# Adjacency attention with an MLP and two layer norms: b3 spread by a product, other warm-up products, y2 of group 0 ahead of group 3's leaky step

**Profiler page.** The page is one execution under the profiler, slowest core; times in us unless marked ns, Lnnn a source line. Parts: engine busy times, 40 slices in busy tenths (PEclk is TensorE's granted clock), DMA queues, the critical chain, the costliest instruction groups (busy, mean ns, idle before and its releaser), DMA issues. The chain is left out here.

```text
span 188.4 us, 4529 instructions
## 1 busy us (share of the span) xinstructions
PE 168.9 (90%) x1009; PEld 127.0 (67%) x1009; DVE 163.2 (87%) x1007; ACT 161.4 (86%) x619; POOL 139.7 (74%) x236
## 2 busy tenths in 40 slices
PE   2859899999999999999999999999999999999400
PEld 1345677778777777777877777877777777777200
DVE  1485479999999999999999999999999999877780
ACT  2355799999999999999999999999999999988621
POOL 4233566688888888888988888888888888984633
PEclk9978999999999999999999999999999999999955
DMA  4889996778777657667665666676735111131113
GB/s 109 217 199 213 207 221 174 187 221 217 210 214 196 193 158 208 188 165 192 169 171 168 189 189 186 197 195 186 207 117 167 56 56 36 37 100 61 56 56 111
DMA packets 70075, 30.12 MB, mean 160 GB/s; under 512 B 20000, under 2 KB 70048, under 8 KB 70048
## 3 DMA queue, kind: packets, MB, share of 16 engines
q1 hardware_dynamic: 68480, 29.31, 59.3%
q10 hardware_dynamic: 1568, 0.53, 1.2%
HBM read 21.43 MB, written 8.39 MB: 158 GB/s over the span
## 5 line engine op out<-in xcount | busy, mean ns | idle before, releaser
L243 POOL TENSOR_SCALAR o<-r,rstd,nmr 128x128 f32<-128x128 f32 x96 | 41.9, 452 | 7.8 <-DVE nmr L353 7.7
L614 PEld LDWEIGHTS sx_ps<-pT,x 128*128 128x128 f32 x256 | 34.2, 195 | 15.9 <-issue 15.8
L235 POOL TENSOR_TENSOR u<-x,b_bc 128x512 f32<-128x512 f32 x32 | 40.8, 1276 | 0.0
L229 POOL TENSOR_TENSOR score<-score,smax 128x256 f32<-128x256 f32 x32 | 19.6, 612 | 25.8 <-DVE smax L298 25.8
L639 PE MATMUL z_ps<-W3c,y 128*128 128x128 f32 x256 | 37.0, 288 | 1.7 <-ACT y L515 1.7
L361 DVE SCALAR_TENSOR_TENSOR z_ps<-z_ps,rstd,g_bc 128x128 f32<-128x128 f32 x128 | 36.2, 351 | 0.2
L523 ACT ACTIVATE sq_junk<-z_ps 128x128 f32<-128x128 f32 x128 | 33.6, 276 | 1.9 <-PE z_ps L639 1.6
L614 PE MATMUL sx_ps<-pT,x 128*128 128x128 f32 x256 | 34.7, 280 | 0.5 <-ACT pT L496 0.5
L639 PEld LDWEIGHTS z_ps<-W3c,y 128*128 128x128 f32 x256 | 31.0, 191 | 6.1 <-ACT y L515 1.8
L633 PEld LDWEIGHTS z_ps<-Wc,sx 128*128 128x128 f32 x256 | 33.6, 192 | 1.5 <-issue 0.3
L289 DVE CUSTOM_DVE_ANT_0 e_junk<-xe,own_ps 128x128 f32<-128x128 f32 x128 | 32.9, 280 | 1.1 <-DMA xe<-in_x 1.1
(11 more groups left out here) (65 smaller groups left out, 238.7 us busy)
## 6 DMA issues: line engine op xcount, KB each, us to landing
x<-in_x SPq DMA_DIRECT2D x32, 256.0 KB, 3.2
out<-o SPq DMA_DIRECT2D x32, 256.0 KB, 3.2
xe<-in_x SPq DMA_DIRECT2D x63, 128.0 KB, 3.4
adj<-in_adj SPq DMA_DIRECT2D x64, 64.0 KB, 2.9
W_sb<-in_L_gnn_W ACTq DMA_DIRECT2D x3, 64.0 KB, 3.2
xe<-in_x ACTq DMA_DIRECT2D x1, 128.0 KB, 3.0
W_sb<-in_L_gnn_W SPq DMA_DIRECT2D x1, 64.0 KB, 1.9
b_bc<-in_L_gnn_b ACTq DMA_DIRECT2D x1, 64.0 KB, 4.2
```

Source lines behind the costliest of these rows:

```text
L235: pool.tensor_tensor(u[g % 4][:, :, :], xt[g % RING][:, :, :], each_tile(b_bc), ALU.add).then_inc(u_made, 1)
L243: last = pool.tensor_scalar(o[g % RING][:, s, :], r[g % RING][:, s, :], rstd[(g + 1) % RING][:, 1, s:s + 1], nmr[g % RING][:, s:s + 1], op ...
L614: last = T.matmul(sx_ps[:, s * P:(s + 1) * P], xt[g % RING][:, s, :], pT[g % 2][:, s, :, :].rearrange("p t i -> p (t i)"), start=True, sto ...
```

**Starting point.**

| | us |
|---|---|
| median of three runs | 190.47 |
| profiled execution, own time | 190.18 |
| its span, first to last instruction | 188.4 |
| TensorE busy | 168.9 (90%) |
| VectorE busy | 163.2 (87%) |
| ScalarE busy | 161.4 (86%) |
| GpSimd busy | 139.7 (74%) |

**Reference program.**

```python
def ref(h, adj, W, a, ln_g, ln_b, W1, b1, W2, b2, W3, b3, k):      # k = 64
    Whc = (h @ W).reshape(B, C, k, Fd)
    e = leaky(squeeze(Whc @ a), 0.2)
    blocks = the 64x64 blocks on the diagonal of adj
    scores = softmax(blocks * e[..., :, None], axis=-1)
    out = einsum('bcij,bcjf->bcif', scores, Whc)
    y = leaky(out @ W1 + b1, 0.01)
    y = leaky(y @ W2 + b2, 0.01)
    y = y @ W3 + b3
    z = y + out
    z = layernorm(z) * ln_g + ln_b
    return z
x = layernorm(x + ref(x, adj, ...))        # x is 8 x 2048 x 128, adj 8 x 2048 x 2048, all float32
```

**Patch.** b3 is loaded as one row instead of a copy for every partition, and a product with a row of ones spreads it over the partitions in PSUM; the centring on ScalarE and the split on VectorE work in PSUM, and the split moves from after `e_half(1, ...)` to before `exp_sums(0)`. The second half of the first adjacency tile is issued by ScalarE's queue instead of SyncE's. W1 is issued after that and after b3; W2, b1 and b2 after `exponentials(0)`; ln_b and ln_g after `prob_copy(0)`. In the fill, ScalarE runs third_bias after WW1's product, third_weights after `prob_copy(1)`, `hidden_1(0)` ahead of `leaky_e(2)` and `hidden_2(0)` ahead of `leaky_e(3)`; the loop's order stays. The `keep_busy` counts go from 8, 2, 2 to 3, 1, 1 in new places and 16, 3, 3 in the old ones.

```diff
-        g_bc, b_bc, b3_bc = (sb(f"{n}_bc", [P, F]) for n in ("g", "b", "b3"))
+        g_bc, b_bc = (sb(f"{n}_bc", [P, F]) for n in ("g", "b"))
+        b3_row = sb("b3_row", [1, F])
...
+        WW1_ps, b3_ps = y2_ps[:, 0:F], y2_ps[:, F:2 * F]
+        b3c_ps, b3_rest, b3_rest2 = (y1_ps[:, F * i:F * (i + 1)] for i in range(3))
...
             def load_adj(g):
                 if real(g):
                     wait(sync, scaled, g - RING)
-                    for t in range(2):
+                    for t in halves_of(g):        # range(2 if g else 1)
...
-            def third_bias_parts():
+            def third_bias_high():
                 dve.wait_ge(b3c_made, 1)
-                then(V.tensor_copy(b3_hi[:, :], b3c[:, :]))
-                then(V.tensor_tensor(b3_rest[:, :], b3c[:, :], b3_hi[:, :], ALU.subtract))
-                then(V.tensor_copy(b3_mid[:, :], b3_rest[:, :]))
-                then(V.tensor_tensor(b3_rest2[:, :], b3_rest[:, :], b3_mid[:, :], ALU.subtract))
+                then(V.tensor_copy(b3_hi[:, :], b3c_ps))
+                then(V.tensor_tensor(b3_rest, b3c_ps, b3_hi[:, :], ALU.subtract))
+
+            def third_bias_low():
+                then(V.tensor_copy(b3_mid[:, :], b3_rest))
+                then(V.tensor_tensor(b3_rest2, b3_rest, b3_mid[:, :], ALU.subtract))
 
             def third_bias_rows():
-                V.tensor_copy(b3_rows[0:1, :], b3_hi[0:1, :]).then_inc(b3_made, 1)
-                V.tensor_copy(b3_rows[32:33, :], b3_mid[32:33, :]).then_inc(b3_made, 1)
+                V.tensor_copy(b3_rows[0:1, :], b3c_ps[0:1, :]).then_inc(b3_made, 1)
+                V.tensor_copy(b3_rows[32:33, :], b3_rest[32:33, :]).then_inc(b3_made, 1)
                 V.tensor_copy(b3_rows[64:65, :], b3_rest2[64:65, :]).then_inc(b3_made, 1)
...
             maxima(0)
+            third_bias_high()
+            third_bias_low()
             exp_sums(0)
             inverses(0)
             e_half(1, 0)
             e_half(1, 1)
-            third_bias_parts()
+            third_bias_rows()
             maxima(1)
-            third_bias_rows()
...
             act.dma_start(xe[0][BLK:P, 0:TG, :], half_rows_of(0, 1)).then_inc(xe_loaded[0], 16)
+            act.dma_start(at[0][BLK:P, :, :], blocks_of(0, 1)).then_inc(adj_loaded[0], 16)
+            act.preload_act_table_set("natural_log_exp_and_others")
+            act.dma_start(b3_row[:, :], b3.rearrange("(o f) -> o f", o=1)).then_inc(b3_loaded, 16)
             act.dma_start(W1_sb[:, :], W1[:, :]).then_inc(w1_loaded, 16)
-            act.preload_act_table_set("natural_log_exp_and_others")
-            act.dma_start(b3_bc[:, :], everywhere(b3)).then_inc(b3_loaded, 16)
-            for dst, src in ((W3_sb, W3), (W2_sb, W2), (b1_sb, column(b1)), (b2_sb, column(b2))):
-                act.dma_start(dst[:, :], src[:, :]).then_inc(w_loaded, 16)
+            act.dma_start(W3_sb[:, :], W3[:, :]).then_inc(w_loaded, 16)
...
             def third_bias():
-                act.wait_ge(b3_loaded, 16)
-                S.activation(b3_copy[:, :], b3_bc[:, :], ACT.Identity, accum_out=b3_sum[:, 0:1]).then_inc(b3_summed, 1)
+                act.wait_ge(ww1_done, 1)
+                S.activation(b3_copy[:, :], b3_ps, ACT.Identity, accum_out=b3_sum[:, 0:1]).then_inc(b3_summed, 1)
...
             leaky_e(0)
             third_bias()
+            S.activation(WW1[:, :], WW1_ps, ACT.Copy).then_inc(ww1_made, 1)
             exponentials(0)
-            act.wait_ge(ww1_done, 1)
-            S.activation(WW1[:, :], y2_ps[:, 0:F], ACT.Copy).then_inc(ww1_made, 1)
+            for dst, src in ((W2_sb, W2), (b1_sb, column(b1)), (b2_sb, column(b2))):
+                act.dma_start(dst[:, :], src[:, :]).then_inc(w_loaded, 16)
+            leaky_e(1)
+            prob_copy(0)
             for dst, src in ((b_bc, ln_b), (g_bc, ln_g)):
                 act.dma_start(dst[:, :], everywhere(src)).then_inc(b_loaded, 16)
-            leaky_e(1)
-            prob_copy(0)
-            act.wait_ge(w_loaded, 16 * 4)
-            third_weights()
             exponentials(1)
             sx_copy(0)
+            act.wait_ge(w_loaded, 16 * 4)
+            hidden_1(0)
             leaky_e(2)
-            hidden_1(0)
             prob_copy(1)
+            third_weights()
             exponentials(2)
+            hidden_2(0)
             leaky_e(3)
             for n in range(1, LAST):
-                hidden_2(n - 1)
                 normalised(n - 4)
...
                 root(n - 1)
+                hidden_2(n)
...
             pe.wait_ge(const_made, 4)
+            keep_busy(3)
             pe.wait_ge(wa_loaded, 32)
             T.transpose(sx_ps[:, 0:P], W_sb[:, :], ident[:, :]).then_inc(W_turned, 1)
+            keep_busy(1)
             pe.wait_ge(a_wide_made, 1)
             pe.wait_ge(WT_made, 1)
             T.matmul(wa_ps, a_wide[:, :], WT[:, :], start=True, stop=True).then_inc(wa_done, 1)
+            keep_busy(1)
+            pe.wait_ge(b3_loaded, 16)
+            T.matmul(b3_ps, ones_f[0:1, :], b3_row[0:1, :], start=True, stop=True)
             pe.wait_ge(w1_loaded, 16)
-            T.matmul(y2_ps[:, 0:F], WT[:, :], W1_sb[:, :], start=True, stop=True).then_inc(ww1_done, 1)
+            T.matmul(WW1_ps, WT[:, :], W1_sb[:, :], start=True, stop=True).then_inc(ww1_done, 1)
...
-            keep_busy(8)
+            keep_busy(16)
             turn(0)
-            keep_busy(2)
+            keep_busy(3)
             attend(0)
-            keep_busy(2)
+            keep_busy(3)
             pe.wait_ge(ww1_made, 1)
+            pe.wait_ge(b3_made, 3)
             layer_1(0)
             turn(1)
             pe.wait_ge(Wc_made, 1)
-            pe.wait_ge(b3_made, 3)
             z_of_sx(0)
```

More of the change, by code:

```diff
@@ L56, in program @@
         a_sb, b1_sb, b2_sb = (sb(f"{n}_sb", [P, 1]) for n in ("a", "b1", "b2"))
-        g_bc, b_bc, b3_bc = (sb(f"{n}_bc", [P, F]) for n in ("g", "b", "b3"))
+        g_bc, b_bc = (sb(f"{n}_bc", [P, F]) for n in ("g", "b"))
+        b3_row = sb("b3_row", [1, F])
         WT, WW1 = sb("WT", [P, F]), sb("WW1", [P, F])
         a_wide = sb("a_wide", [P, P])
-        Wc, W3c, b3c = sb("Wc", [P, F]), sb("W3c", [P, F]), sb("b3c", [P, F])
+        Wc, W3c = sb("Wc", [P, F]), sb("W3c", [P, F])
         wmean = sb("wmean", [P, 4])
@@ L67, in program @@
         b3_hi, b3_mid = (sb(f"b3_{n}", [P, F], bf16) for n in ("hi", "mid"))
-        b3_rest, b3_rest2 = sb("b3_rest", [P, F]), sb("b3_rest2", [P, F])
         b3_rows = sb("b3_rows", [P, F], bf16)
@@ L163, in _, with halves_of @@
         def _(sync):
+            def halves_of(g):
+                return range(2 if g else 1)
             def load_xe(g):
@@ L166, in load_xe @@
                     wait(sync, e_summed, g - RING)
-                    for t in range(2 if g else 1):
+                    for t in halves_of(g):
                         sync.dma_start(xe[g % RING][BLK * t:BLK * t + BLK, :, :],
@@ L477, in third_bias @@
                 act.wait_ge(b3_mean_made, 1)
-                S.activation(b3c[:, :], b3_copy[:, :], ACT.Identity, bias=b3_sum[:, 1:2]).then_inc(b3c_made, 1)
+                S.activation(b3c_ps, b3_copy[:, :], ACT.Identity, bias=b3_sum[:, 1:2]).then_inc(b3c_made, 1)
             def exponentials(g):
@@ L586, in _, with keep_busy @@
             T = nc.tensor
+            def keep_busy(products):
+                for _ in range(products):
+                    T.matmul(z_ps[2][:, :, :], ones[:, :], each_tile(ones), start=True, stop=True)
             pe.wait_ge(const_made, 4)
+            keep_busy(3)
             pe.wait_ge(wa_loaded, 32)
             T.transpose(sx_ps[:, 0:P], W_sb[:, :], ident[:, :]).then_inc(W_turned, 1)
+            keep_busy(1)
             pe.wait_ge(a_wide_made, 1)
@@ L592, in _ @@
             T.matmul(wa_ps, a_wide[:, :], WT[:, :], start=True, stop=True).then_inc(wa_done, 1)
+            keep_busy(1)
+            pe.wait_ge(b3_loaded, 16)
+            T.matmul(b3_ps, ones_f[0:1, :], b3_row[0:1, :], start=True, stop=True)
             pe.wait_ge(w1_loaded, 16)
-            T.matmul(y2_ps[:, 0:F], WT[:, :], W1_sb[:, :], start=True, stop=True).then_inc(ww1_done, 1)
-            def keep_busy(products):
-                for _ in range(products):
-                    T.matmul(z_ps[2][:, :, :], ones[:, :], each_tile(ones), start=True, stop=True)
+            T.matmul(WW1_ps, WT[:, :], W1_sb[:, :], start=True, stop=True).then_inc(ww1_done, 1)
             def turn(g):
```

**Forecast.** Only the fill could change the time: about 1.1 us earlier at the copy of sx plus 0.2 to 0.3 us from y2 moves the hand-over about 1.3 us, less a little for group 2's leaky step. Forecast 189.3 us, range 188.3 to 191.0.

**Effect.** New time over old: 1.0092, so slower.

| | before | after |
|---|---|---|
| median of six runs, us | 190.87 | 192.43 |
| lowest to highest, us | 190.04 to 191.40 | 191.39 to 192.96 |
| ratio to before, 95% interval | | 1.0092 (1.0066 to 1.0119) |
| profiled execution, own time, us | 190.18 | 191.39 |
| its span, us | 188.4 | 189.6 |

The changed kernel is slower by 0.9%, 1.6 to 1.8 us. One thing must be kept in mind: the profiled execution, at 191.39 us, is the quickest of the six. What its trace shows explains about 1.2 us of the loss; the rest is in runs of which other traces tell.

The account below looks back on a forecast made before the run.

Parts of the forecast that it names:

- The bound: Whole kernel: engines are busy nearly all the time from 30 us, so the change acts only in the fill, shifting the end equally.
- The hand-over to the loop: Start of group 0's last TensorE product, 20.29 us before; claimed to move about 1.3 us earlier, and the end with it.
- Group 2's leaky step, later, costs "a little": ScalarE in the fill: this step comes later, taking "a little", not sized, off the hand-over's gain of about 1.3 us.
- The adjacency tile: Group 0's wait in the fill, until 7.39 us before: issuing the second half beside the first brings it some 0.7 us earlier.
- Most of that is lost to the b3 split: Four VectorE steps ahead of the first sums: the turn moves only from 11.01 us to about 10.8, unless TensorE is late.
- The clock: TensorE at 12 to 13 us: warm-up products keep it high, so group 0's eight attention products take 1.0 us less.
- y2 of group 0 earlier: In the fill, moving it ahead of group 3's leaky step gives 0.2 to 0.3 us more.
- The way to the slower side: Sixteen products before the first turn take 6.3 us, turn at 13.3 us, end near 192 us; slower by over 1%: 0.06.

**Why the prediction was wrong.**

The changed kernel takes 192.43 us where 189.3 was forecast, with 191.0 as the upper end: slower by 0.9%, interval 0.7 to 1.2%, where a small gain was expected. The main cause is that the change ties the score chain of the first groups to TensorE's chain of group 0, by ScalarE's order, and at the same time makes TensorE's chain late, by sixteen warm-up products that wait behind a later W1 and, as it seems, by the b3 split. With the sixteen cut to ten the ratio to before fell from 1.0092 (1.0066 to 1.0119) to 1.0040 (1.0024 to 1.0057), and with ScalarE's steps around the first hidden layer of group 0 put in another order as well, to 0.9981 (0.9961 to 1.0002). So the products cost about 1.0 us (by the difference of two sessions' ratios) and the order about 1.1 us (within one session). Together that is a little more than the loss, since the kernel without both ends 0.4 us below before.

**The bound: only the fill can be changed, and its shift is carried to the end.** Right. The lag of 1.1 us at 25 us is 1.2 us at the end.

**The hand-over to the loop is the last product of TensorE for group 0, and the end moves as its start does.** This is the step that failed. That product came 0.19 us earlier (20.10 us instead of 20.29), and the kernel got slower. The loop starts with ScalarE's squares of group 0, and ScalarE runs them behind the exponential of group 3. Even in the kernel before the squares started at 21.78 us behind that exponential, while z had been complete since 21.42: the chain that I followed had 0.36 us of slack. The other runs from the leaky step of group 2 over its scores, shift, exponential and sums to the scores of group 3. It moved from 15.42 to 16.70 us at its head and from 21.37 to 22.48 at its foot. The start of the squares of group 0 goes with the time of the execution in the traces: 21.41 us and 189.80, 21.78 and 190.18, 22.89 and 191.39, 23.29 and 191.89, 24.03 and 192.36 (the warm-up products alone, before, the changed kernel, and that kernel with group 2's leaky step or with the split put back). In a later session they are 23.07 and 191.43 with ten products, and 21.39 and 190.16 with the other order too. TensorE's chain still counts where it ends last: with group 2's leaky step late alone the squares waited for it, at 23.58 us, and that execution took 192.94.

**Group 2's leaky step, later, costs "a little".** I saw it and gave it no size; the sum leaves it about 0.1 us. Behind hidden_1(0), ScalarE's step for the first hidden layer of group 0, it came 1.28 us later, and 1.11 us of that reach the squares in the profiled execution. Put late alone, in the kernel before, it cost 2.6 us (1.8 to 3.4), about 1.3 of them by its lag and the rest with TensorE, which then idled 2.24 us and ran its next products at the lower clock. Put back alone, in the changed kernel, it gave too little to be measured in the median of eight runs. In the trace the exponential of group 2 ran at 19.25 us though its scores were ready at 17.62: third_weights, moved behind the copy of group 1, took 0.98 us ahead of it, and hidden_1(0) was late itself, at 16.91 us, as the turn had stood behind the warm-up products. On the Trainium skill's page "TensorE: Matmul & The Clock Gate" (Architectural detail) ScalarE's queue is said to be strictly first in, first out; that trace agrees, with those 1.6 us of a ready exponential behind steps that it doesn't need.

**The adjacency tile comes about 0.7 us earlier.** Right in kind; the scores of group 0 started 1.17 us earlier, at 6.22 us.

**Most of that is lost to the b3 split, and the turn is at 10.8 us.** The loss was undersized: the turn was at 11.51 us in the profiled execution, later than the 11.01 of before. W1 was issued at 3.76 us instead of 1.92, its product ran at 7.25 instead of 5.17, ScalarE's b3 steps wait for that product now, and so VectorE's split ended at 10.09 us and the sums began at 10.13. They had begun at 9.63. With the split put back behind group 1's e sums the probabilities of group 0 were ready at 10.53 us instead of 11.45, 0.9 us earlier. And a late turn is paid for at the scores of group 2 too, since their leaky step now stands behind TensorE's first layer.

**The clock.** Right in the trace: the attention products took 1.13 us instead of 2.04. But at the copy of sx only 0.3 us of the 1.1 were left, after the late turn, and with the warm-up products alone in the kernel before the end moved by 0.4 us (0.0 to 0.8), not by 1.0, because the exponential of group 3 moved by no more than 0.38. Even those products don't seem to keep the clock up each time: four of that kernel's ten runs have a mean granted clock of 0.967 to 0.968 and are its four slowest, 190.19 us and more.

**y2 of group 0 earlier by 0.2 to 0.3 us.** It ran 0.18 us earlier, and that bought nothing by itself, as the squares waited for the other chain. It may have spared a loss: with the leaky step late and y2 left in its old place TensorE idled 2.24 us and the granted clock fell, and in the changed kernel, with y2 ahead of group 3's leaky step, it idled 1.01 us and the clock stayed up. No run has the change without this move, so that is argued and not shown.

**The way to the slower side: sixteen products at the slow pace hold the turn back.** This was a mechanism that did act, taken for an exception at 6%; but it acts on the time through hidden_1(0) and the scores of group 2, where the prediction had it delay the hand-over. In two traces with sixteen behind the late W1 they took 5.05 and 5.56 us, about 0.43 us apart at first and 0.22 after that, and the turn waited until 12.5 and 12.8 us. In the changed kernel's own trace they were 0.22 us apart from the start, in the quickest of six runs. So its profile understates what the products cost in its median. That the other five ran with the slow pace was not traced; it is inferred from the 1.0 us and the scatter that went with ten. The clock on record points the same way: the profiled execution has the lowest mean granted clock of the six, 0.973, the other five have 0.976 (191.89 us) to 0.979 (192.96 us), and the two traced executions with sixteen products at the slow pace have 0.977 and 0.978. The Trainium skill's page "TensorE: Matmul & The Clock Gate" (What's actually happening) says that one kernel can show 6, 11 or 14 slow products from run to run; the traces here agree that the number varies, with none of sixteen in one execution and about seven in another, of a kernel with the same TensorE code (5.05 us for sixteen, at 0.43 us each and then 0.22).

What stays open: the price of the early b3 split by itself. With it moved back the ratio was 1.0061 (1.0020 to 1.0102), which overlaps that of the changed kernel, and the traced execution had the slow pace. But two of its eight runs took 190.02 and 190.14 us, 0.4 and 0.5 above the quickest of the kernel before in that session, and the quickest of the changed kernel was 1.4 above its own. So where the products run quickly the early split may cost about a microsecond; no trace shows it. With ten products and the other order it costs nothing that shows (0.9981). Nor was ScalarE's order undone with all sixteen products in place.

**What to carry to other kernels.**

Where a pipeline fills, find every chain that meets at the loop's first step, and how far apart they end: here the one that I followed ended 0.36 us ahead of the other, so 0.18 us gained on it were worth nothing and a loss on the other counted in full. Where an engine works its steps in the written order, a short step whose input is ready and that feeds another chain goes ahead of a step that waits for a third engine, not behind it. And size a warm-up by its slow pace: products ahead of real work must be done when that work is ready even if the clock comes up late, and the profile of a kernel should be compared with its median before it is taken for the typical run.

**What the runs showed of the hardware.**

- The granted clock in the rows is 1.00 from the first microsecond on, also where equal products start 0.43 us apart (7.6 to 10.6 us in the changed kernel with group 2's leaky step put back) and 0.22 us apart later. The rows showed the lower level (0.50, 1.2 GHz) only after a fall within the trace. Where the row does read 0.50, in the kernel before, two such products took 1.03 us (from 14.24 us); at 1.00 three took 0.81 us (changed kernel, from 11.78 us). So the slow pace at the start looks like the lower level, which the row doesn't show there, and the pace of equal products is the better witness.
- The clock came down after TensorE had idled 2.11 us (kernel before, 0.50 at 12 to 15 us) and 2.24 us (the kernel before with group 2's leaky step late, 0.50 at 22 to 25 us); in the trace of the kernel before with the changed warm-up products alone it idled 1.29 us, and in that of the changed kernel 1.01 us, and the clock stayed up.
- The same TensorE code ran its sixteen warm-up products at either pace: 3.62 us in the changed kernel, 5.05 and 5.56 us in two kernels that differ from it only in the order on ScalarE or VectorE. With sixteen behind the late W1 the times scattered over 1.6 to 2.5 us (three kernels), with ten over 0.7 to 1.0 us (two kernels), and with sixteen behind the early W1, the warm-up products alone, over 0.7 us. The kernel before, whose clock falls in the fill in its trace, scattered over 1.4 to 2.0 us itself.
